# A Mamba layer and a mixture of experts on one core: softplus stages moved into the convolution, shared results a step apart, jobs spread anew, expert weights loaded ahead

## The chip, the core and the metric

One Trainium2 chip, one of its cores. The metric is the time of one execution in device microseconds. TensorE (PE) multiplies and transposes, VectorE (DVE), ScalarE (ACT) and GpSimd (POOL) work element by element, SyncE (SP) issues most DMAs. The engines run by themselves and meet at semaphores, which the kernel sets and waits for by hand.

## The reference

```python
x = _layernorm(x + mamba(x))          # x: 8 sequences of 512 tokens, 512 wide, f32
x = _layernorm(x + moe(x))

# mamba: 1024 inner channels, 16 states, a convolution of 4 taps
xs, res = split(rmsnorm(x) @ W_in)
xs = silu(conv(xs)); dt_r, B, C = split(xs @ W_xp)
delta = softplus(dt_r @ W_dt + b_dt)
h = h * exp(delta * A) + delta * B * xs      # a scan over 512 tokens, for 16 states
y = (sum_n h * C + xs * D) * silu(res);  out = y @ W_out + x

# moe: 8 experts of 352 hidden units, the best 2 of each token, and a shared expert
y = silu(x @ w1[e]) * (x @ w3[e]) @ w2[e]; out = 2.5 * (weighted routed) + shared
```

## The kernel before, in words

The first part, `mamba`, works through 8 sequences (b = 0 to 7) of 32 steps each. A step k takes two blocks of 128 channels (a group of GW = 2) and two states (PAIR = 2): 4 scans over 512 tokens. The blocks change every 8 steps, so 4 groups of 8 steps make up a sequence. In each step

- POOL writes v = du * B for two steps ahead (`inputs`, L463, 128x2048), and multiplies the odd state by C (`weigh_odd`, L471) in 20 of 32 steps. In the other 12 (`ODD_ON_DVE`) DVE does it. The ring of v has 4 places, so `inputs(k + 2)` waits until PE has summed step k - 2 (`turned`).
- ACT writes the decay exp(delta * A) of each scan into one of three PSUM banks (`decay`, L663), one to four scans ahead, and a copy of C for DVE (`copy_c`, L671). In step k the four calls `next_decay(k, 0..3)` stand between other work. Each waits for the scan that frees its bank.
- DVE does four scans (L965) and the multiplications by C (`weigh`, L973).
- PE sums the states by transposing them into PSUM (`sum_states`, L850).

Everything else of the Mamba layer, and the shared expert, is cut into jobs that are hung into these steps by the table `JOBS_AT`: for each step a first half and a second half of (kind, number, sequence offset). PE fills a PSUM bank (`fill`) in the step, ACT or DVE empties it (`consume`) at the end of the step for the first half and in the middle of the next step for the second half. Two banks, 6 and 7, are given to the jobs in turn, so a fill waits until the job two places before it is emptied. The kinds: `xt` transposes the normed input; `u` is a block of xs with its convolution (ACT writes the last tap, L592, DVE adds the three others, L925); `dt`, `bc`, `delta` lead to the softplus; `res` is the gate, `fin` the gated block (DVE, L939), `out` a row tile of the output projection; `x1t`, `h`, `v`, `down` are the shared expert for the sequence before. `down` is its result: ACT copies it to the single tile shared_y (L633) and `give_down` stores it by a DMA on ACT's queue. The next copy waits for that store.

The softplus of a group is made in stages, by tables of steps: `soft_exp` (3 ACT instructions of 128x1024), `soft_log` (2), POOL's `make_lack`, ACT's `clamp_lack` (1), POOL's `make_delta` and `make_du`. `make_su` writes the skip term (2 ACT instructions of 128x512). ACT's stages stood at the end of a step, behind `next_decay(k, 3)`. Steps 13 to 20 are those in which DVE convolves a block.

SP loads B and C for each step from DRAM (b_bc, c_bc), the weights, and x_in, the next sequence's input. x_in also holds x1_t, which `down` reads, so `load_x(b + 1)` waits until PE has filled all `down` of sequence b - 2. SP issues in order: what stands behind a waiting DMA waits as well.

The second part, `moe`, begins when the first has ended. It routes the tokens (a chain of small DVE instructions, each waiting for the one before, `then`), lists them by expert (`tiles_of` on DVE, `list_tokens` on PE), and in between does the shared expert on the KEPT = 4 last row tiles. Then POOL gathers the rows of 71 tiles (L1213), and PE, ACT and DVE work through these. PE begins them when all experts' weights are in (`w_loaded`), `owners` is done (`rows_made`), and the first tile is gathered. POOL's first gather waits for the last kept tile (`y_made`, DVE L1551).

## Time and profile before

| what | value |
|---|---|
| median of 3 runs | 2963.81 us (2962.18 to 2964.71) |
| the profiled execution: its own time | 2964.35 us |
| its span in the profile | 2962.6 us |
| DVE, POOL, PE, ACT busy | 2024.2, 1990.3, 2414.7, 1720.3 us |
| first scan to last scan of `mamba` | 89.3 to 2133.2 us |
| routing and kept tiles | 2166.9 to 2258.0 us |
| the 71 tiles begin | 2270.4 us |

Times in the rows below count from the span's start. The span leaves out 1.7 us around it. The eight sequences begin (first scan, DVE) at 89.34, 337.10, 591.80, 852.20, 1114.33, 1374.13, 1635.97 and 1896.37 us. Sequence 4 (1114.33 to 1374.13) is the one that most rows come from.

### The profile page before, as it was taken

The numbers are of one execution on the slowest core, as the hardware profiler recorded it, in microseconds if no ns is written. First come the engines' busy times: TensorE is split into PE (matmuls) and PEld (weight loads), VectorE is DVE, ScalarE is ACT, GpSimd is POOL, SyncE is SP. The second block draws the span as 40 slices with busy tenths as digits, with TensorE's granted clock in tenths as the row PEclk, the third lists the DMA queues.
The fourth block names the chain that finished last, engine by engine and source line by source line (L and its number), as shares of the span: only waits on it lengthen the run. The fifth ranks groups of instructions, "written<-read, shape, count | busy, mean of one in ns | idle before, by whom it ended". The sixth has DMA issues, their size and how long they took to land. (4 is left out here: it accounts for less than half of the span.)

```text
span 2962.6 us, 31042 instructions
## 1 busy us (share of the span) xinstructions
PE 2414.7 (82%) x9769; PEld 1454.1 (49%) x9769; DVE 2024.2 (68%) x2349; ACT 1720.3 (58%) x2702; POOL 1990.3 (67%) x750
## 2 busy tenths in 40 slices
...
GB/s 121 161 150 161 179 175 152 164 168 191 145 173 174 169 158 163 184 158 171 167 176 154 168 177 167 156 160 184 113 162 239 65 67 68 64 64 65 64 135 298
DMA packets 188606, 446.48 MB, mean 151 GB/s; under 512 B 21784, under 2 KB 21912, under 8 KB 187160
## 3 DMA queue, kind: packets, MB, share of 16 engines
...
## 5 line engine op out<-in xcount | busy, mean ns | idle before, releaser
L965 DVE TENSOR_TENSOR_SCAN v<-ps,v 128x512 f32<-128x512 f32 x1024 | 1200.1, 1206 | 118.6 <-ACT ps L663 99.8
L463 POOL TENSOR_TENSOR v<-du,b_bc 128x2048 f32<-128x2048 f32 x256 | 1160.9, 4539 | 149.8 <-PE ps L850 129.6
L663 ACT ACTIVATE ps<-delta,a_neg 128x512 f32<-128x512 f32 x1024 | 691.0, 690 | 295.5 <-DVE v L965 294.5
L803 PE MATMUL ps<-xn_t,w_in 128*128 128x512 f32 x1024 | 533.7, 671 | 151.2 <-DVE u L925 95.6
L850 PE MATMUL ps<-ident,v 128*128 128x128 f32 x4096 | 555.9, 285 | 85.0 <-POOL v L471 83.0
L850 PEld LDWEIGHTS ps<-ident,v 128*128 128x128 f32 x4096 | 499.2, 148 | 236.4 <-issue 136.8
L1213 POOL DMA_INDIRECT xg<-x_dram,got x71 | 67.5, 951 | 567.1 <-PE moe_ps L1293 476.4
L973 DVE TENSOR_TENSOR v<-v,ps 128x1024 f32<-128x1024 f32 x352 | 420.9, 1196 | 40.2 <-ACT ps L671 40.1
L471 POOL TENSOR_TENSOR v<-v,c_bc 128x1024 f32<-128x1024 f32 x160 | 377.7, 2361 | 59.9 <-DVE v L965 59.7
L803 PEld LDWEIGHTS ps<-xn_t,w_in 128*128 128x128 f32 x1024 | 211.2, 217 | 402.6 <-issue 241.0
L1302 PE MATMUL moe_ps<-w,xt 128*128 (+1 forms) x1200 | 373.9, 465 | 1.8 <-ACT xt L1391 1.5
L1302 PEld LDWEIGHTS moe_ps<-w,xt 128*128 128x128 f32 x1200 | 225.4, 193 | 117.2 <-issue 6.5
L1535 DVE TENSOR_TENSOR gated<-moe_ps,act_h 128x352 f32<-128x352 f32 x75 | 39.3, 525 | 348.2 <-ACT act_h L1397 348.2
L671 ACT ACTIVATE ps<-c_bc 128x512 f32<-128x512 f32 x352 | 211.1, 600 | 94.7 <-DVE v L973 86.3
L839 PE MATMUL ps<-w_out,sres 128*128 128x512 f32 x512 | 235.7, 605 | 18.5 <-DVE acc L949 17.7
L1397 ACT ACTIVATE act_h<-moe_ps 128x352 f32<-128x352 f32 x75 | 34.8, 464 | 348.5 <-PE moe_ps L1302 348.5
L925 DVE SCALAR_TENSOR_TENSOR u<-ps,conv_w,u 128x511 f32<-128x511 f32 (+2 forms) x192 | 143.7, 748 | 119.7 <-ACT u L592 115.1
L1316 PE MATMUL moe_ps<-w,gt 128*128 (+3 forms) x450 | 205.9, 593 | 1.8 <-DVE gt L1544 1.8
L822 PE MATMUL ps<-x_in,w_f 128*128 128x512 f32 x336 | 153.9, 601 | 3.4 <-ACT sres L615 2.5
L839 PEld LDWEIGHTS ps<-w_out,sres 128*128 128x128 f32 x512 | 94.7, 195 | 117.1 <-issue 96.3
L1543 DVE COPY gt<-moe_ps 128x256 f32<-128x256 f32 x75 | 31.8, 424 | 168.1 <-PE moe_ps L1308 168.1
L1422 ACT ACTIVATE y<-moe_ps 128x512 f32<-128x512 f32 x71 | 42.4, 597 | 142.2 <-PE moe_ps L1316 142.2
...
## 6 DMA issues: line engine op xcount, KB each, us to landing
b_bc<-bc_rows_dram SPq DMA_DIRECT2D x256, 512.0 KB, 4.5
c_bc<-bc_rows_dram SPq DMA_DIRECT2D x512, 256.0 KB, 3.9
w_in<-w_in_dram SPq DMA_DIRECT2D x128, 256.0 KB, 2.9
...
x_in<-x_dram SPq DMA_DIRECT2D x8, 1024.0 KB, 7.6
acc<-x_dram SPq DMA_DIRECT2D x8, 1024.0 KB, 8.0
```

What stands on the lines that cost most here:

```text
L463: pool.tensor_tensor(v[:, k % RING_V], du[:, GW * g:GW * (g + 1)].unsqueeze(2).to_broadcast(each), b_bc[:, k % RING_BC].unsqueeze(1).to_br ...
L471: pool.tensor_tensor(h, h, c_bc[:, k % RING_BC, 1].unsqueeze(1).to_broadcast([P, GW, L]), ALU.mult).then_inc(odd_weighed, 1)
L663: act.activation(da_ps[s % RING_DA][:], delta[:, blk], ACT.Exp, scale=a_neg[:, blk, state:state + 1]).then_inc(da_made, 1)
L671: act.activation(c_ps[:], c_bc[:, k % RING_BC, n], ACT.Copy).then_inc(c_copied, 1)
L803: last = pe.matmul(bank[:], w_in[:, n % W_RING, c], xn_t[:, c, :], start=c == 0, stop=c == KC - 1)
L822: last = pe.matmul(bank[:], w_f[:, n % F_RING, c], x1_t[:, c], start=c == 0, stop=c == KC - 1)
L839: last = pe.matmul(bank[:], sres[:, g * GB + j, tt * P:(tt + 1) * P], w_out[:, g * GB + j], start=j == 0, stop=j == GB - 1)
L850: return pe.matmul(y_ps[tt // 2][:, (tt % 2 * GW + j) * P:(tt % 2 * GW + j + 1) * P], src[:, tt * P:(tt + 1) * P], ident[:], is_transpose= ...
L965: dve.tensor_tensor_scan(h, da_ps[s % RING_DA][:], h, 0.0, ALU.mult, ALU.add).then_inc(scanned, 1)
L973: dve.tensor_tensor(h, h, c_ps[:].unsqueeze(1).to_broadcast([P, GW, L]), ALU.mult).then_inc(weighed, 1)
L1302: last_mm = pe.matmul(out[:, 0:HID], xt[:, 0, c], w13[:, e, c, lo:lo + HID], start=c == 0, stop=c == KC - 1)
L1316: last_mm = pe.matmul(y_ps[:], gt[0:hi - lo, n], w2[0:hi - lo, e, n], start=n == 0, stop=n == len(HC) - 1)
```

## The change

1. The job table is spread anew. `down` 1, 2, 3 move from (31, first), (0, first), (0, second) to (31, second), (0, second), (1, second), so the four results stand one step apart. `fin` 0 and 1 go from steps 13 and 14 to 10 and 12, `x1t` 3 from 12 to 13, `delta` 6 and 7 from 8 to 6 and 7, `v` 0 and 1, `res` 0 and 1, `fin` 4 and 5 change places in steps 25 to 27. `SCALE_AT`, `SKIP_AT` and `LAYERNORM_AT` move by a step or two.
2. In steps 13 to 19 (`CONV_STEPS`) ACT's softplus stages and `make_su` stand behind the second decay and ahead of the third.
3. In `moe`, SP issues the loads of three kept rows, then all experts' weights, then the fourth kept row. Before, kept rows and weights took turns.
4. In `moe`, loops over the 8 experts of 32 or 71 elements become single DVE instructions of 256 or 568 elements.

```diff
 JOBS_AT = {
-    0: ((("down", 2, -2),), (("down", 3, -2),)),
-    1: ((("fin", 6, -1), ("fin", 7, -1)), ()),
+    0: ((), (("down", 2, -2),)),
+    1: ((("fin", 6, -1), ("fin", 7, -1)), (("down", 3, -2),)),
...
-    8: ((("res", 6, 0),), (("delta", 6, 0), ("delta", 7, 0))),
+    8: ((("res", 6, 0),), ()),
...
-    25: ((("res", 0, 1),), (("v", 0, -1),)),
-    26: ((("res", 1, 1),), (("fin", 4, 0), ("fin", 5, 0))),
-    27: ((("v", 1, -1),), ()),
+    25: ((("v", 0, -1),), ()),
+    26: ((("res", 0, 1),), (("v", 1, -1),)),
+    27: ((("res", 1, 1),), (("fin", 4, 0), ("fin", 5, 0))),
...
-SKIP_AT = {3: (1, 0), 13: (2, 0), 17: (3, 0), 26: (0, 1)}
+SKIP_AT = {3: (1, 0), 15: (2, 0), 18: (3, 0), 26: (0, 1)}
+
+CONV_STEPS = range(13, 20)
...
                     next_decay(k, 1)
                     silus(b, k, 1, past, last)
+                    if k in CONV_STEPS:
+                        stages(b, k, last)
                     if k > 0:
                         give_down(b, jobs_at(k - 1, 1, past, last))
+                    elif not first:
+                        give_down(b - 1, jobs_at(STEPS - 1, 1, past - 1, False))
                     next_decay(k, 2)
...
+            for n in range(KEPT_RING):
+                load_kept(n)
+            for n in range(E):
+                sp.dma_start(w13[:, n], t["w13"][n]).then_inc(w_loaded, 16)
+                sp.dma_start(w2[:, n], t["w2"][n]).then_inc(w_loaded, 16)
+            for n in range(KEPT_RING, KEPT):
+                load_kept(n)
...
             for c in range(TOPK):
-                for e in range(E):
-                    then(dve.tensor_scalar(hot[:, c, e], chosen[:, c], float(e), None, ALU.is_equal))
+                then(dve.tensor_tensor(hot[:, c], chosen[:, c].unsqueeze(1).to_broadcast(each),
+                                       slot[:, 0:E].unsqueeze(2).to_broadcast(each), ALU.is_equal))
...
-            for e in range(E):
-                then(dve.scalar_tensor_tensor(place[:, e], route_ps[:, e * NT:(e + 1) * NT], starts[:, e:e + 1], base[:, e],
-                                              ALU.add, ALU.add))
+            then(dve.tensor_tensor(base[:], base[:], starts[:].unsqueeze(2).to_broadcast(each), ALU.add))
+            then(dve.tensor_tensor(place[:], route_ps[:, 0:E * NT].rearrange("p (e i) -> p e i", e=E), base[:], ALU.add))
...
-                for e in range(E):
-                    then(dve.tensor_scalar(past[:, e], slot[:], ends[:, e:e + 1], None, ALU.is_ge))
+                slots = [P, E, MOE_TILES]
+                then(dve.tensor_tensor(past[:], slot[:].unsqueeze(1).to_broadcast(slots), ends[:].unsqueeze(2).to_broadcast(slots), ALU.is_ge))
```

On ACT, steps 13 to 15 of a sequence, from the tap of step 13 (`u<-ps`) to that of step 15. Before:

```order
L592 ACTIVATE u<-ps,conv_b,conv_w 128x512
L663 ACTIVATE ps<-delta,a_neg 128x512 x2
L671 ACTIVATE ps<-c_bc 128x512
L663 ACTIVATE ps<-delta,a_neg 128x512
L542 ACTIVATE soft_e<-du 128x1024
L544 ACTIVATE du<-soft_e 128x1024
L546 ACTIVATE du<-du 128x1024
L567 ACTIVATE su<-u,skip 128x512 x2
L663 ACTIVATE ps<-delta,a_neg 128x512
L592 ACTIVATE u<-ps,conv_b,conv_w 128x512
```

With the change:

```order
L594 ACTIVATE u<-ps,conv_b,conv_w 128x512
L665 ACTIVATE ps<-delta,a_neg 128x512
L544 ACTIVATE soft_e<-du 128x1024
L546 ACTIVATE du<-soft_e 128x1024
L548 ACTIVATE du<-du 128x1024
L665 ACTIVATE ps<-delta,a_neg 128x512
L673 ACTIVATE ps<-c_bc 128x512
L621 ACTIVATE x_in<-ps 128x4x128
L665 ACTIVATE ps<-delta,a_neg 128x512 x2
L594 ACTIVATE u<-ps,conv_b,conv_w 128x512
```

The three instructions of `soft_exp` went from just ahead of the next tap to just behind this one, `make_su` went two steps on, and the copy of `x1t` 3 came in.

On ACT, steps 31 and 0, from the first shared result (`shared_y`) on; y_t is `take_y`. Before:

```order
L633 ACTIVATE shared_y<-ps 128x512
L663 ACTIVATE ps<-delta,a_neg 128x512
L641 DMA out_dram<-shared_y 128x512
L663 ACTIVATE ps<-delta,a_neg 128x512
L671 ACTIVATE ps<-c_bc 128x512
L633 ACTIVATE shared_y<-ps 128x512
L663 ACTIVATE ps<-delta,a_neg 128x512
L641 DMA out_dram<-shared_y 128x512
L552 ACTIVATE soft_ln<-du 128x1024
L554 ACTIVATE soft_ln<-soft_ln 128x1024
L663 ACTIVATE ps<-delta,a_neg 128x512
L671 ACTIVATE ps<-c_bc 128x512
```

With the change:

```order
L643 DMA out_dram<-shared_y 128x512
L665 ACTIVATE ps<-delta,a_neg 128x512
L673 ACTIVATE ps<-c_bc 128x512
L665 ACTIVATE ps<-delta,a_neg 128x512
L554 ACTIVATE soft_ln<-du 128x1024
L556 ACTIVATE soft_ln<-soft_ln 128x1024
L665 ACTIVATE ps<-delta,a_neg 128x512
L673 ACTIVATE ps<-c_bc 128x512
L635 ACTIVATE shared_y<-ps 128x512
L665 ACTIVATE ps<-delta,a_neg 128x512
L643 DMA out_dram<-shared_y 128x512
```

Between a store and the next copy to shared_y there were two instructions, and now there are seven.

On SP, in `moe`: w are the weights of an expert (w13, then w2), xg the kept rows. Before, from the shared expert's weights on:

```order
L1140 DMA w<-w_dram 128x2816
L1141 DMA w<-w_dram 128x1536
L1152 DMA xg<-x_dram 128x512
L1154 DMA w<-w_dram 128x2816
L1155 DMA w<-w_dram 128x1536
L1152 DMA xg<-x_dram 128x512
```

With the change:

```order
L1150 DMA w<-w_dram 128x2816
L1151 DMA w<-w_dram 128x1536
L1160 DMA xg<-x_dram 128x512 x3
L1165 DMA w<-w_dram 128x2816
L1166 DMA w<-w_dram 128x1536
```

After the last row before, two more kept rows and seven more experts follow, one of the kept rows behind a wait for `y_made`. With the change all eight experts follow at once, and that kept row stands behind them.

## Rows read from the trace of the kernel before

**Rows 1.** Windows, stages of sequences 1 and 4: stretch, its length, each engine's busy time.

```profile
337.10:361.55 24.45, 19.52 (x92) 15.39 (x93) 23.04 (x24) 20.88 (x28) 23.36 (x7) 0.79 0.59 196
1114.33:1144.75 30.42, 24.70 (x122) 17.36 (x121) 23.18 (x24) 22.19 (x31) 23.75 (x8) 0.89 0.56 196
1144.75:1216.09 71.34, 55.22 (x253) 34.88 (x252) 63.85 (x65) 61.65 (x116) 71.03 (x27) 0.90 0.52 163
1216.09:1298.29 82.20, 66.86 (x259) 37.47 (x259) 68.15 (x72) 54.11 (x74) 66.47 (x21) 0.94 0.55 173
1298.29:1374.13 75.84, 73.78 (x309) 41.28 (x308) 71.36 (x68) 57.68 (x88) 69.41 (x21) 1.00 0.50 158
```

**Rows 2.** Windows, step 13 to step 21 of sequences 0 to 6: the sum.

```profile
sum 576.92, PE 467.18 PEld 263.13 DVE 477.04 ACT 374.58 POOL 465.12; mean PE 66.74 PEld 37.59 DVE 68.15 ACT 53.51 POOL 66.45
```

**Rows 3.** Windows, first scan to POOL's sixth `inputs`, sequences 2 to 7.

```profile
sum 186.68, PE 149.60 PEld 104.91 DVE 140.40 ACT 134.05 POOL 142.26; mean PE 24.93 PEld 17.48 DVE 23.40 ACT 22.34 POOL 23.71
```

**Rows 4.** Timeline of DVE, steps 13 to 19 of sequence 4: start, length, idle before.

```profile
1220.35 2.32 DVE L925 SCALAR_TENSOR_TENSOR u<-ps,conv_w,u 128x511 f32<-128x511 f32 x3 [1.93 <-ACT u L592]
...
1225.96 0.66 DVE L939 TENSOR_TENSOR sres<-ps,sres 128x512 f32<-128x512 f32 x1
...
1232.46 2.31 DVE L925 SCALAR_TENSOR_TENSOR u<-ps,conv_w,u 128x511 f32<-128x511 f32 x3 [3.60 <-ACT u L592]
...
1261.79 2.32 DVE L925 SCALAR_TENSOR_TENSOR u<-ps,conv_w,u 128x511 f32<-128x511 f32 x3 [1.76 <-ACT u L592]
...
1274.38 2.32 DVE L925 SCALAR_TENSOR_TENSOR u<-ps,conv_w,u 128x511 f32<-128x511 f32 x3 [3.22 <-ACT u L592]
...
1283.24 2.31 DVE L925 SCALAR_TENSOR_TENSOR u<-ps,conv_w,u 128x511 f32<-128x511 f32 x3 [0.34 <-ACT u L592]
```

**Rows 5.** Timeline of ACT, steps 13 and 14 of sequence 4.

```profile
1226.70 1.04 ACT L542 ACTIVATE soft_e<-du 128x1024 f32<-128x1024 f32 x1
...
1229.83 1.32 ACT L567 ACTIVATE su<-u,skip 128x512 f32<-128x512 f32 x2
...
1235.94 0.69 ACT L663 ACTIVATE ps<-delta,a_neg 128x512 f32<-128x512 f32 x1 [2.94 <-DVE v L965]
```

**Rows 6.** Timeline of POOL, step 15 of sequence 4.

```profile
1241.65 4.54 POOL L463 TENSOR_TENSOR v<-du,b_bc 128x2048 f32<-128x2048 f32 x1 [5.26 <-PE ps L850]
```

**Rows 7.** Timeline of ACT, step 1 of sequence 4.

```profile
1131.32 0.60 ACT L633 ACTIVATE shared_y<-ps 128x512 f32<-128x512 f32 x1 [4.54 <-DMA out_dram<-shared_y]
```

**Rows 8.** The page's DMA issues: count, size, us to landing.

```profile
x_in<-x_dram SPq DMA_DIRECT2D x8, 1024.0 KB, 7.6
```

**Rows 9.** Timeline of DVE, step 26 of sequence 4.

```profile
1337.55 0.69 DVE L935 TENSOR_TENSOR gated_t<-ps,gated_t 128x512 f32<-128x512 f32 x1 [1.19 <-PE ps L822]
```

**Rows 10.** Timeline of PE, start of the 71 tiles.

```profile
2270.39 1.11 PE L1293 MATMUL moe_ps<-identity,xg 128*128 128x128 f32 x4 [12.38 <-DMA w<-w_dram]
```

**Rows 11.** Timeline of POOL, the first gather.

```profile
2260.50 1.19 POOL L1213 DMA_INDIRECT xg<-x_dram,got  x1 [89.78 <-DVE y L1551]
```

**Rows 12.** Line L1213, the gathers.

```profile
DMA to landing us min/median/max: 3.1/3.3/7.5
```

**Rows 13.** Line L1154, weight loads: duration ns, first and last start us.

```profile
L1154 SPq DMA_DIRECT2D w<-w_dram x8: 432/455/648, 2175.7 to 2239.8; - x8
```

**Rows 14.** Groups of DVE, 2187.9 to 2260 us: busy us, mean ns, idle before.

```profile
L1517 DVE TENSOR_TENSOR past<-list_tile,slot 128x568 f32<-128x568 f32 x4 | 3.0, 742 | 0.0
L1474 DVE TENSOR_SCALAR hot<-chosen 128x32 f32<-128x32 f32 x16 | 2.9, 181 | 0.6
...
L1526 DVE TENSOR_SCALAR past<-slot,ends 128x71 f32<-128x71 f32 x8 | 2.0, 256 | 0.2
L1495 DVE SCALAR_TENSOR_TENSOR place<-moe_ps,starts,base 128x32 f32<-128x32 f32 x8 | 2.0, 250 | 0.3
L1489 DVE TENSOR_SCALAR place<-edge,size 128x32 f32<-128x32 f32 x8 | 1.9, 242 | 0.3
...
L1498 DVE TENSOR_TENSOR hot<-hot,place 128x256 f32<-128x256 f32 x2 | 0.8, 425 | 0.1
```

More of the change, by code:

```diff
@@ L43 @@
     5: ((("out", 7, -1),), ()),
-    6: ((("res", 4, 0),), ()),
-    7: ((("res", 5, 0),), ()),
-    8: ((("res", 6, 0),), (("delta", 6, 0), ("delta", 7, 0))),
+    6: ((("res", 4, 0),), (("delta", 6, 0),)),
+    7: ((("res", 5, 0),), (("delta", 7, 0),)),
+    8: ((("res", 6, 0),), ()),
     9: ((("res", 7, 0),), (("xt", 0, 1),)),
-    10: ((("xt", 1, 1),), (("xt", 2, 1),)),
[1 row of a table added]
     11: ((("xt", 3, 1),), (("x1t", 0, -1), ("x1t", 1, -1))),
-    12: ((("x1t", 2, -1), ("x1t", 3, -1)), (("u", 0, 1),)),
-    13: ((("fin", 0, 0),), (("u", 1, 1),)),
-    14: ((("fin", 1, 0),), (("u", 2, 1),)),
[3 rows of a table added]
     15: ((("h", 0, -1),), (("u", 3, 1),)),
@@ L68 @@
     30: ((("v", 2, -1),), (("down", 0, -1),)),
-    31: ((("down", 1, -1),), ()),
+    31: ((), (("down", 1, -1),)),
 }
@@ L76 @@
            "x1t": TT, "h": 3, "v": 3, "down": TT}
-LOAD_X_AT, SQUARE_AT, X_ROOT_AT, SCALE_AT = 1, 3, 4, 6
+LOAD_X_AT, SQUARE_AT, X_ROOT_AT, SCALE_AT = 1, 3, 4, 7
 SILU_U_AT = {(17, 0): 0, (20, 1): 1}
@@ L93 @@
 MEANS_AT, LN_ROOT_AT = 6, 6
-LAYERNORM_AT = {7: (0, 1), 11: (2, 3)}
+LAYERNORM_AT = {8: (0, 1), 10: (2, 3)}
 LOAD_F_AT = {8: (0, 1, 2), 16: (3,), 17: (4,), 18: (5,)}
@@ L679, in take_y, with stages @@
                     act.activation(y_t[:, 2 * n:2 * n + 2], y_ps[n][:].rearrange("p (i d) -> p i d", i=2), ACT.Copy).then_inc(y_taken, 1)
+            def stages(b, k, last):
+                for g, d in stage_at(CLAMP_AT, k, last):
+                    clamp_lack(b + d, g)
+                for g, d in stage_at(EXP_AT, k, last):
+                    soft_exp(b + d, g)
+                for g, d in stage_at(LN_AT, k, last):
+                    soft_log(b + d, g)
+                for g, d in stage_at(SKIP_AT, k, last):
+                    make_su(b + d, g)
             def silus(b, k, place, past, last):
```

30 lines of the change are left out of this document (10 added, 20 removed), and 4 rows, old and new, of the table JOBS_AT.

## The prediction

> **What bounds the kernel now.** I read the page's busy shares first. They are an average over stages with different limits, so I asked for windows and cut each sequence at four marks: its first scan, the start of POOL's sixth `inputs` (dbu 5), the first scan of step 13, and that of step 21. Sequence 4 gives 30.4 + 71.3 + 82.2 + 75.8 us [rows 1]. Over the four DVE is busy 226.5 and POOL 230.7 of 259.8 us. The reader should look at who is full in each row. From dbu 5 to step 13 POOL is busy 71.0 of 71.3 us: POOL is the bound, and DVE's waits there (7.5 us idle) cost nothing, since the scans of step 13 start when POOL has written their input. In the three others nobody is full. From step 13 to 21 DVE is busy 68.2 and POOL 66.5 of 82.2 us; from step 21 on DVE 71.4 of 75.8; in the first stretch POOL 23.8 and DVE 23.2 of 30.4.
>
> The timeline of DVE from step 13 says what it waits for: ACT's last tap, by 1.93, 3.60, 1.76 and 3.22 us, against 0.34 in a step where ACT has nothing else to do [rows 4]. The timeline of ACT shows why: in step 13 the three instructions of `soft_exp` and `make_su` run from 1226.70 to 1231.15, ahead of the tap that DVE needs, and afterwards ACT sits idle for 2.94 us behind the tap while DVE convolves [rows 5]. In the first stretch ACT waits 4.54 us for the store of a shared result [rows 7], holding up decays, copies of C and `fin` 7's bank. Sequence 1 has no shared results in its first two steps and takes 24.5 instead of 30.4 us [rows 1].
>
> In `moe` I followed PE back from the first of the 71 tiles: it is idle for 12.38 us until the last weights land [rows 10].
>
> **The change, part by part.**
>
> *Stages in the convolution steps.* Stages of 3.2 (exp), 2.1, 1.1 us and 1.3 us (`make_su`) [rows 5] (the two between by 1.05 us for each instruction of 128x1024) move into the 2.94 us hole. The decay behind them feeds the second scan of the next step, more than 3 us away, so even the exp's 0.3 us overhang is free; if that cover were gone, each stage would cost its own length, as today. I lay the steps out with rows' durations. Step 13: `x1t` 3 is no longer ahead of u 0's bank, so PE fills u 0 about 1 us sooner: 1.93 falls to 0.9. Step 14: 3.60 to 0.34, 3.3 gained, as u 2 also has a bank that is free early. Step 17: `clamp_lack` leaves, `take_y` (1.1) stays ahead of the decay: 0.95 gained of 1.76. Step 18: `make_su` leaves, the two table loads and silus of step 17 stay: 1.25 of 3.22. `fin` 0 and 1 (0.58 of pitch each) leave steps 13 and 14 for 10 and 12, where POOL is the bound: 1.2. Together 1.0 + 3.3 + 0.95 + 1.25 + 1.2 = 7.7 us a sequence, or 576.9 us for seven [rows 2] less 54.
>
> Does POOL let it through? POOL's own work from 13 to 21 is 66.5 us and DVE's would be 67, in 74.7. POOL now idles 5.26 us in step 15, waiting for PE to sum step 13 [rows 6], which stood behind u 2's matmuls, and those behind a convolution that was late. That wait goes. `clamp_lack` in step 16 needs POOL's `make_lack`; by the layout this ends some 3.8 us before ACT asks. Between dbu 5 and 13 I give nothing: `delta` 6 and 7, `SCALE_AT` and `LAYERNORM_AT` shrink waits of ACT and DVE beside a full POOL.
>
> *Shared results a step apart.* Each store now has seven instructions of ACT and about 6 us to land in. Bounds for first scan to dbu 5: 24.5 us, as in sequence 1, and the average now, 186.7 / 6 = 31.1 [rows 3]. I take 26. The reason for not taking 24.5: `down` 3 moves from the first step to the second half of step 1, behind `fin` 6 in its bank, and is filled at about 17 us after the sequence's first scan, instead of 11. `load_x` waits for it in SP's queue. Behind it stand the C of step 4 and the B of step 5. They wait for ACT's copy at about 20 us anyway, but x_in needs some 7 us to land [rows 8], until 24, and B lands 1.5 to 2 us behind it. So 6 x 26 = 156, 31 us less. The last stretch keeps its length up to there: `down` 1 in step 0 finds its store landed long ago.
>
> *Steps 25 to 27.* v 0 is filled a half step earlier and emptied at the end of step 25, so its wait of 1.19 us [rows 9] goes; v 1 will wait some 0.4 in step 27. 0.7 us in six sequences, 4 us. POOL gets to `inputs(28)` 3.5 us sooner, which is slack, as DVE is dense from there to step 0.
>
> *Routing on DVE.* 16 instructions at 0.215 us of pitch (181 ns and the gap) become 2 of 256 elements. Such an instruction is not in the trace with both operands broadcast; the nearest is L1498, 0.425 [rows 14]. I take it, with bounds of 0.3 and 0.75 (the 568-element one). 16 x 0.215 - 2 x 0.46 = 2.5. The 8 at 0.242 and the 8 at 0.250 become 1 and 2: 8 x 0.276 - 0.46 = 1.7, 8 x 0.286 - 0.92 = 1.4. All are on the chain to the lists, 5.7 us. By the bounds it would be 6.3 or 4.0. `owners`: 8 x 0.29 become one at 0.74 [rows 14], 1.6 us, off the path once the kept tile's sum no longer waits behind it.
> The Trainium skill ("VectorE: DVE Perf Modes", section "Mode 2×_2P — use both read ports for one tensor") says that f32 `tensor_scalar` in SBUF makes two results a cycle and `tensor_tensor` one, which speaks against this edit. At its 0.96 GHz that is an estimate of 0.13 us more per instruction of 256 elements, 0.7 us in all, and the 5.7 would have been 6.4 without it; the row of 0.425 us has it inside.
>
> *Weights ahead.* Before, only three experts were loaded by then, and the five others waited behind the fourth kept row until 2235.7, landing at 2270.4 [rows 10, 13]: 34.7 us for five, 6.9 us each. Eight, issued from 2179 on, need 55 us at that rate, until 2234, long before use. Next late is the gather. Kept tiles end at 2258.0 on PE, 2252.3 with the 5.7. Its sum needs 0.7, POOL starts 0.9 after (2253.9 against 2260.50 [rows 11]), and 3.3 us later, at most 7.5 [rows 12], the rows are there: 2257.4 against 2270.4, 13 us. With 7.5 it would be 9.
>
> *Sum.* 54 + 31 + 4 + 13 = 102 us. The profiled execution took 2964.35 us (1.7 outside its span), 0.5 over the median of the runs. 2964.35 - 102 = 2862.
>
> **The rivals.**
>
> *B and x_in do not collide* (0.15): first scan to dbu 5 comes to 24.5 as in sequence 1, and PE is granted its higher clock level, 2.4 GHz, more of the time, as in the 75.8 us stretch (1.00 against 0.94 and 0.90 [rows 1]). 9 us more for the first, some 1 us a sequence for the second: 2845. Against it: PE's order puts `down` 3 behind `fin` 6.
>
> *A new wait takes half of the convolution's gain* (0.2): each u fill waits for the convolution before it, 3.6 us warm and 5.3 after idling, and in step 14 there is only about 1.4 us to spare; or POOL's `turned` waits come back, since POOL and DVE have only 8 us a sequence each to spare. Half of 54: 2889.
>
> *Slower than before* (0.02): SP's queue. `load_x` blocks SP until `down` 3 is filled, with B of step 5 behind it. Each us that dbu 5 comes later than 26 costs 6. It decides at 17 us, dbu 5 at 43 us after the first scan: x_in would have to be issued at 34 instead of 17. For it: nothing but the order in the queue; against: PE's fill of `down` 3 waits for nothing later than `fin` 6.
>
> *The change does nothing* (0.01): if DVE's idle time were all POOL's, the time would stay within 0.2%. 7.5 us of ACT's lateness in step 13 to 18 beside an idle POOL says no.
>
> The forecast itself, 2852 to 2876, has 0.6. The rest, 0.02, lies beyond the half-gain case.
>
> **How the numbers follow.** A measurement of this kernel tells 0.2% (6 us) from no change. All cases but two are faster: 0.97, 0.01 the same, 0.02 slower. The range takes in the quicker rival and most of the half-gain one: 2840 to 2888.
>
> **What would show it in the new profile.** First scan to dbu 5 near 26 us, POOL's sixth `inputs` ended by the DMA of b_bc. dbu 5 to step 13 unchanged at 71.3. Step 13 to 21 near 74.7, the waits for L592's tap (now L594) at most 2 us, none above 0.4 in step 14, and POOL's wait of 5.26 gone. No wait above 1 us for the store of shared_y, against 4.54 [rows 7]. PE's wait at the first tile ended by the gather, not by w. It would be wrong if POOL's idle time showed up in the 71.3, if the clamp in step 16 waited for POOL, or if the pitch of the 71 tiles moved.

## The result and the profile after

| | before | after |
|---|---|---|
| time, median | 2963.36 us (4 runs, 2962.18 to 2964.71) | 2871.51 us (4 runs, 2867.11 to 2876.25) |
| ratio, 95% interval | | 0.9693, 0.9677 to 0.9708 |
| profiled execution: span, granted clock | 2962.6 us, 0.912 | 2870.7 us, 0.918 |
| end of the last scan | 2133.16 us | 2054.30 us |

The change is worth 92 us of the 102 forecast, and the time lies in the range. The Mamba part gave 78.9 us (89 forecast), `moe` 13.0 (13 forecast). First the stages of sequence 4 and the two sums, as windows of the changed kernel: stretch, length, busy time of PE, PEld, DVE, ACT and POOL, granted clock, DMA share, GB/s. They answer [rows 1 to 3].

```profile
1074.43:1104.03 29.60, 26.87 (x122) 17.79 (x121) 25.93 (x26) 23.76 (x34) 23.02 (x7) 0.88 0.55 196
1104.03:1175.35 71.32, 54.55 (x252) 36.31 (x251) 62.88 (x64) 60.48 (x113) 71.00 (x27) 0.88 0.50 163
1175.35:1250.26 74.91, 64.68 (x255) 36.64 (x254) 66.97 (x69) 54.08 (x73) 66.35 (x21) 0.95 0.58 190
1250.26:1325.11 74.85, 73.38 (x315) 41.73 (x314) 71.38 (x69) 57.68 (x88) 70.12 (x21) 1.00 0.48 163
...
sum 527.43, PE 450.32 PEld 254.01 DVE 468.86 ACT 376.12 POOL 464.61; mean PE 64.33 PEld 36.29 DVE 66.98 ACT 53.73 POOL 66.37
...
sum 162.13, PE 144.66 PEld 95.03 DVE 148.08 ACT 138.03 POOL 138.24; mean PE 24.11 PEld 15.84 DVE 24.68 ACT 23.01 POOL 23.04
```

The first sum is step 13 to 21 in sequences 0 to 6: 576.9 became 527.4, 49.5 gained of 54. The second is first scan to dbu 5 in sequences 2 to 7: 186.7 became 162.1, 24.6 gained of 31. dbu 5 to step 13 stayed at 71.3 beside a full POOL, and the last stretch, from step 21 on, became 1.0 us shorter in each of six sequences (0.7 forecast). The sequence shown is the worst of the six in its first stretch, and that is the subject below.

The timeline of DVE, steps 13, 14, 17 and 18 of sequence 4, with the wait for ACT's tap (now L594), answers [rows 4]:

```profile
1179.40 2.32 DVE L935 SCALAR_TENSOR_TENSOR u<-ps,conv_w,u 128x511 f32<-128x511 f32 x3 [1.72 <-ACT u L594]
...
1187.67 2.31 DVE L935 SCALAR_TENSOR_TENSOR u<-ps,conv_w,u 128x511 f32<-128x511 f32 x3 [0.34 <-ACT u L594]
...
1215.09 2.32 DVE L935 SCALAR_TENSOR_TENSOR u<-ps,conv_w,u 128x511 f32<-128x511 f32 x3 [0.81 <-ACT u L594]
...
1226.35 2.32 DVE L935 SCALAR_TENSOR_TENSOR u<-ps,conv_w,u 128x511 f32<-128x511 f32 x3 [1.90 <-ACT u L594]
```

3.60, 1.76 and 3.22 us became 0.34, 0.81 and 1.90, as laid out. Only step 13 did not follow: 1.93 became 1.72, where 0.9 was expected. The timeline of POOL shows that its 5.26 us of waiting in step 15 [rows 6] is 1.61 now, in step 16, and how dbu 4 and dbu 5 of sequence 4 wait:

```profile
1095.37 4.53 POOL L465 TENSOR_TENSOR v<-du,b_bc 128x2048 f32<-128x2048 f32 x1 [2.45 <-PE ps L860]
1104.03 4.55 POOL L465 TENSOR_TENSOR v<-du,b_bc 128x2048 f32<-128x2048 f32 x1 [4.14 <-DMA b_bc<-bc_rows_dram]
...
1204.11 4.55 POOL L465 TENSOR_TENSOR v<-du,b_bc 128x2048 f32<-128x2048 f32 x1 [1.61 <-PE ps L860]
```

The timeline of ACT: the wait for a shared result's store, 4.54 us in [rows 7], is 1.12.

```profile
1085.41 0.60 ACT L635 ACTIVATE shared_y<-ps 128x512 f32<-128x512 f32 x1 [1.12 <-DMA out_dram<-shared_y]
```

In `moe` PE's wait at the first tile is ended by the gather and no longer by w [rows 10]; the eight experts' weights are all issued by 2118.2 us, 56 us before POOL issues the first gather (2174.12):

```profile
2178.38 1.09 PE L1306 MATMUL moe_ps<-identity,xg 128*128 128x128 f32 x4 [5.91 <-DMA xg<-x_dram,got]
```

```profile
L1166 SPq DMA_DIRECT2D w<-w_dram x8: 432/710/4184, 2100.5 to 2118.2; - x8
```

The groups of DVE there (busy us, mean ns, idle) answer [rows 14]: the instruction of 256 elements with both operands broadcast took 0.425 us, the value taken, and the one of 568 elements 0.736.

```profile
L1538 DVE TENSOR_TENSOR past<-slot,ends 128x568 f32<-128x568 f32 x1 | 0.7, 736 | 0.0
...
L1487 DVE TENSOR_TENSOR hot<-chosen,slot 128x256 f32<-128x256 f32 x1 | 0.4, 425 | 0.0
```

Two steps are left to explain: the 0.8 us that step 13 did not give, and the 26 us of the first stretch, which came out at 27.0 on average.

### The profile page after: what moved, and what is told of

It reads as the page before. It is cut to its first block and busy times, and to the rows that moved or that the text cites. A ratio compares the mean times of both kernels' runs of the same rounds, so it can differ in the third digit from the quotient of the medians.

```text
span 2870.7 us, 31008 instructions
## 1 busy us (share of the span) xinstructions
PE 2393.0 (83%) x9769; PEld 1449.5 (50%) x9769; DVE 2020.9 (70%) x2315; ACT 1720.1 (60%) x2702; POOL 1989.8 (69%) x750
## 5 line engine op out<-in xcount | busy, mean ns | idle before, releaser
L860 PE MATMUL ps<-ident,v 128*128 128x128 f32 x4096 | 562.5, 288 | 101.9 <-POOL v L473 99.0
L813 PE MATMUL ps<-xn_t,w_in 128*128 128x512 f32 x1024 | 505.2, 641 | 96.3 <-DVE u L935 62.7
L473 POOL TENSOR_TENSOR v<-v,c_bc 128x1024 f32<-128x1024 f32 x160 | 377.6, 2360 | 49.5 <-DVE v L975 49.5
L813 PEld LDWEIGHTS ps<-xn_t,w_in 128*128 128x128 f32 x1024 | 200.8, 207 | 320.7 <-issue 218.7
L673 ACT ACTIVATE ps<-c_bc 128x512 f32<-128x512 f32 x352 | 210.1, 597 | 97.1 <-DVE v L983 89.2
## 6 DMA issues: line engine op xcount, KB each, us to landing
w<-w_dram SPq DMA_DIRECT2D x9, 1408.0 KB, 19.5
```

Source lines behind the costliest of these rows:

```text
L473: pool.tensor_tensor(h, h, c_bc[:, k % RING_BC, 1].unsqueeze(1).to_broadcast([P, GW, L]), ALU.mult).then_inc(odd_weighed, 1)
L673: act.activation(c_ps[:], c_bc[:, k % RING_BC, n], ACT.Copy).then_inc(c_copied, 1)
L813: last = pe.matmul(bank[:], w_in[:, n % W_RING, c], xn_t[:, c, :], start=c == 0, stop=c == KC - 1)
L860: return pe.matmul(y_ps[tt // 2][:, (tt % 2 * GW + j) * P:(tt % 2 * GW + j + 1) * P], src[:, tt * P:(tt + 1) * P], ident[:], is_transpose= ...
```

## The experiments

| kernel | median us | its before | ratio, 95% interval |
|---|---|---|---|
| 1 stages only | 2932.44 | 2964.45 | 0.9891, 0.9876 to 0.9906 |
| 2 shared results only | 2943.69 | 2964.45 | 0.9932, 0.9916 to 0.9947 |
| 3 `moe` only | 2949.66 | 2964.45 | 0.9953, 0.9939 to 0.9966 |
| 4 changed, x_in later | 2866.85 | 2964.45 | 0.9667, 0.9654 to 0.9680 |
| 5 4 and B ahead of C | 2863.42 | 2963.90 | 0.9653, 0.9640 to 0.9667 |
| 6 changed, `fin` 1 in step 11 | 2867.03 | 2963.90 | 0.9673, 0.9660 to 0.9686 |
| 7 5 and 6 together | 2844.79 | 2963.90 | 0.9597, 0.9584 to 0.9610 |
| 8 moved jobs only | 2950.84 | 2963.90 | 0.9956, 0.9940 to 0.9972 |
| 9 routing only | 2958.24 | 2964.18 | 0.9978, 0.9967 to 0.9988 |
| 10 weights only | 2957.48 | 2964.18 | 0.9978, 0.9967 to 0.9988 |
| 11 4 and 6 together | 2860.37 | 2964.18 | 0.9658, 0.9644 to 0.9671 |
| 12 changed, down 2 filled twice | 2867.19 | 2963.57 | 0.9680, 0.9667 to 0.9693 |

The intervals of the changed kernel and of 4, 6 and 12 overlap, and so do those of 4 and 5: differences of 3 to 5 us between them are read from medians and are not clear of noise by themselves. The windows come from one profiled execution of each kernel. Executions of one kernel lie up to 13.5 us apart (2858.59 to 2872.11 in 5, of which the profiled one is the slowest), so a window's gain need not equal that of the medians.

**1. The stages alone**, on the kernel before:

```diff
+CONV_STEPS = range(13, 20)
+                    if k in CONV_STEPS:
+                        stages(b, k, last)
...
+                    if k not in CONV_STEPS:
+                        stages(b, k, last)
```

> The kernel before, with one part of the change: in steps 13 to 19 ACT does exp, log, clamp and su ahead of the third decay (CONV_STEPS); the jobs' table, the shared results and moe are as before. My layout gives 3.3 us in step 14, nothing in step 13 (x1t 3 is still ahead of u 0's bank, and fin 0 and 1 stay), 0.8 to 0.95 in step 17 (where su still is, now ahead of the decay too, so perhaps also the 1.3 of su there), and nothing in step 18: 4.1 to 5.5 us a sequence, 7 of them, 29 to 38 us, so 2925 to 2934. Rival (a wait by POOL or PE takes the place of ACT's): half of that, 2944 or more. If the jobs' table carried the gain of the change, this would lie within 10 us of 2963.

Measured: 32.0 us, inside the 29 to 38 expected. Step 13 to 21 sums to 542.4, 34.6 less. Its DVE timeline, steps 13, 14 and 18 (in 17 it waits 0.81):

```profile
1201.69 2.32 DVE L933 SCALAR_TENSOR_TENSOR u<-ps,conv_w,u 128x511 f32<-128x511 f32 x3 [1.90 <-ACT u L594]
1210.55 2.32 DVE L933 SCALAR_TENSOR_TENSOR u<-ps,conv_w,u 128x511 f32<-128x511 f32 x3 [0.34 <-ACT u L594]
...
1251.06 2.32 DVE L933 SCALAR_TENSOR_TENSOR u<-ps,conv_w,u 128x511 f32<-128x511 f32 x3 [2.41 <-ACT u L594]
```

The 3.3 of step 14 and the 0.95 of step 17 belong to this edit alone; 0.8 of step 18's 1.3 comes along, since `make_su` now stands ahead of a decay.

**2. The shared results alone**, on the kernel before:

```diff
-    0: ((("down", 2, -2),), (("down", 3, -2),)),
-    1: ((("fin", 6, -1), ("fin", 7, -1)), ()),
+    0: ((), (("down", 2, -2),)),
+    1: ((("fin", 6, -1), ("fin", 7, -1)), (("down", 3, -2),)),
...
-    31: ((("down", 1, -1),), ()),
+    31: ((), (("down", 1, -1),)),
```

> The kernel before, with one part of the change: the four shared results a step apart (down 1 and 2 in second halves, down 3 behind fin 6), convolution steps and moe as before. First scan to dbu 5 before: 31.1 us on average in sequences 2 to 7. With the whole change it was 27.0. If these rows alone account for that, this kernel gives 27.0 here too, 25 us in six sequences, 2939. Rival: the store of down 1 beside the loads of b and c is what made fin 7 late in the changed kernel, and it does not depend on the rest, so the same 27; a third reading, that the other moved jobs (v 1 at step 26, fin 4 and 5 at 27) gave part of it, gives 28 to 29 here, and 2945 to 2950.

Measured: 20.8 us, where 25 were expected. First scan to dbu 5 takes 26.7 us on average (160.0 in six, 26.7 less than before), and step 13 to 21 took 3.6 back (580.5 against 576.9): these rows carry that whole stretch, and the other moved jobs give nothing in it. The third reading falls. The six fall in two classes: 25.5 to 25.8 in three, 27.5 to 27.9 in three.

**3, 9 and 10. `moe`, its routing, its weights**, each on the kernel before:

```diff
-                for e in range(E):
-                    then(dve.tensor_scalar(hot[:, c, e], chosen[:, c], float(e), None, ALU.is_equal))
+                then(dve.tensor_tensor(hot[:, c], chosen[:, c].unsqueeze(1).to_broadcast(each),
+                                       slot[:, 0:E].unsqueeze(2).to_broadcast(each), ALU.is_equal))
...
+            for n in range(KEPT_RING):
+                load_kept(n)
+            for n in range(E):
+                sp.dma_start(w13[:, n], t["w13"][n]).then_inc(w_loaded, 16)
```

> The mamba of the kernel before and the moe of the changed one. Predicted 13 us: 5.7 by the routing's chain on DVE and the rest by the weights no longer ending PE's wait; 2950. Rival: the changed kernel's earlier mamba left the DMA queues or the clock in another state, and the moe as such is worth less: 2953 to 2957.

> The kernel before, with only the edits of moe's routing on DVE (the lists and owners), the weights in their old order in SP's queue. Prediction's term: 5.7 us, since the fourth kept row, behind which the weights stand, also comes earlier by as much: 2958. The instructions that take the place of the sixteen and of the eights: 0.425 us each taken, bounds 0.3 and 0.75. Rival: PE's first tile waits for the last weights, whose time does not depend on the routing: no change, 2964.

> The kernel before, with only the weights issued ahead of the later kept rows. Prediction's term: the wait of 12.38 us for w falls to the wait for the first gather, 13 us less the 5.7 of the routing: 7.3 us, 2956.5. Rival: eight experts' weights side by side with the kept rows make the kept tiles late, and the gather, which POOL issues behind the last kept tile's sum, comes no earlier: 3 us or less, 2961.

Measured: 14.8, 5.9 and 6.7 us. The traces split it more finely. PE's first tile in 3, 9 and 10:

```profile
2255.21 1.08 PE L1296 MATMUL moe_ps<-identity,xg 128*128 128x128 f32 x4 [6.03 <-DMA xg<-x_dram,got]
```

```profile
2265.19 1.12 PE L1293 MATMUL moe_ps<-identity,xg 128*128 128x128 f32 x4 [12.29 <-DMA w<-w_dram]
```

```profile
2264.40 1.09 PE L1296 MATMUL moe_ps<-identity,xg 128*128 128x128 f32 x4 [6.73 <-DMA xg<-x_dram,got]
```

Less the end of the last scan in each trace (2131.14, 2134.82, 2132.80) that is 124.1, 130.4 and 131.6 us, against 137.2 before (2270.39 less 2133.16): 13.1, 6.9 and 5.6 gained, where 13, 5.7 and 7.3 were forecast. They add to within 0.6, and the rivals of the three runs fall: with the routing alone PE still waits 12.3 us for w, but all of it comes 6.9 us earlier.

**8. The moved jobs alone**, on the kernel before:

```diff
-    10: ((("xt", 1, 1),), (("xt", 2, 1),)),
+    10: ((("xt", 1, 1), ("fin", 0, 0)), (("xt", 2, 1),)),
...
-    12: ((("x1t", 2, -1), ("x1t", 3, -1)), (("u", 0, 1),)),
-    13: ((("fin", 0, 0),), (("u", 1, 1),)),
+    12: ((("x1t", 2, -1), ("fin", 1, 0)), (("u", 0, 1),)),
+    13: ((("x1t", 3, -1),), (("u", 1, 1),)),
...
-SKIP_AT = {3: (1, 0), 13: (2, 0), 17: (3, 0), 26: (0, 1)}
+SKIP_AT = {3: (1, 0), 15: (2, 0), 18: (3, 0), 26: (0, 1)}
```

> The kernel before, with only the moved jobs: fin 0 and 1, x1t 3, res 0 and 1, v 0 and 1, fin 4 and 5, delta 6 and 7, su to steps 15 and 18, scale and layernorm; no CONV_STEPS, no shared results moved, moe as before. The three other parts measured alone gave 32.0, 20.8 and 14.8 us, 67.6 of the 92.9 of the whole change, so 25 us are left. If the parts add, this kernel takes 2939. My prediction's own terms for these jobs are 1.2 (fin 0 and 1) and 1.0 (u 0, of which 0.2 was seen) in step 13 to 21 and 0.7 behind it, some 2.1 to 2.9 a sequence, plus 1.3 for su out of step 13, whose tap is then late by 1.3 less in step 14: 3.4 to 4.2, 7 times, 24 to 29 us: 2935 to 2940. Rival: the jobs alone are worth little because su at the end of steps 15 and 18 makes the taps of 16 and 19 late (no hole there without CONV_STEPS), and the rest of the gain is an interaction: 2950 or more.

Measured: 13.1 us, where 24 to 29 were expected: 2950.8 is the rival's number, 2950 or more. Its reason is seen in part: behind the `make_su` of step 15 DVE waits 0.90 us for the tap of step 16 in sequence 4, where it waited 0.29 before. But step 15 is longer too, 10.3 instead of 9.7 us, and that is ahead of it. In step 13 to 21 the moved jobs are worth 14.1 us (562.8 in seven sequences). With 34.6 of run 1 that makes 48.7 of the 49.5: in this stretch the parts add. Behind step 21 they do not. There the jobs alone lost 1.0 us in all where the whole change gained 6.0: step 23 takes 7.4 to 7.6 instead of 6.1 us in five of the six sequences. These 7 us are most of the 11 by which the four parts (32.0 + 20.8 + 14.8 + 13.1 = 80.7) miss the whole. Why PE is late in step 23 without the others' edits was not tried.

**4. x_in one step later**, on the changed kernel: `LOAD_X_AT` 2 instead of 1.

> The changed kernel, with x_in issued one step later (LOAD_X_AT 2), so that SP issues it behind the C of step 4 and the B of step 5. My theory for the 27.0 us from first scan to dbu 5 (26 predicted) is that x_in, the B of step 5, the C's and the store of down 1 land together. With x_in behind them B lands in about 3 us less, dbu 5 comes at 24.4 as in sequence 1, 2.6 us less in six sequences: 15 us, 2856. Rival 1: what is late is fin 7 (ACT's wait for the store of down 1), which x_in's place does not touch: no change, 2871. Rival 2: x_in lands too late for the squares that ACT does in step 3 and blocks ACT: slower by 1 to 3 us a sequence, 2880 to 2890.

Measured: 4.7 us better than the changed kernel, by medians of different batches, where 15 were expected. First scan to dbu 5 sums to 155.5, 25.9 each, 6.6 less, and step 13 to 21 took 3.5 back (531.0 against 527.4). The 6.6 lie in sequences 4 to 6 alone (2.5, 2.2 and 1.9 us). Sequences 2, 3 and 7 kept their length to 0.1 us, so x_in's place costs nothing there. In 4 and 6 the granted clock is as low as in the changed kernel (0.87 and 0.93, against 0.88 and 0.94), in 5 it is 1.00. In sequence 4 POOL's wait of 4.14 us for B is 1.34 here:

```profile
1096.70 4.54 POOL L465 TENSOR_TENSOR v<-du,b_bc 128x2048 f32<-128x2048 f32 x1 [2.69 <-PE ps L860]
1102.58 4.54 POOL L465 TENSOR_TENSOR v<-du,b_bc 128x2048 f32<-128x2048 f32 x1 [1.34 <-DMA b_bc<-bc_rows_dram]
```

The 2.69 us ahead of it, POOL's wait for PE (2.45 in the changed kernel), stayed. A collision of DMAs does not explain that.

**12. PE kept busy**, on the changed kernel:

```diff
                 if kind == "down":
                     pe.wait_ge(taken["v"], 3 * (b + 1))
+                    if i == 2:
+                        for n, (lo, hi) in enumerate(HC):
+                            pe.matmul(bank[:], gated[...], w_down[...], start=n == 0, stop=n == len(HC) - 1)
```

> The changed kernel, in which PE does the three products of down 2 twice (the first time for nothing, then again from a fresh start), 2.7 us of work ahead of the two waits of 1.15 and 1.54 us in step 1. In the changed kernel sequences 2, 3 and 7 had a granted clock of 1.00 from first scan to dbu 5 and took 25.7, 26.3 and 25.3 us; in sequences 4, 5 and 6 it was 0.88, 0.94 and 0.94 (0.50 behind those waits) and they took 29.6, 27.7 and 27.6. My theory: PE idles, the clock falls, and down 3 with what stands behind it is filled at half speed. ACT's copy of down 2 waits for a store until 3 us after the fill, so the extra work is hidden, and PE idles less: clock 1.00 in all, 25.3 to 26.3 us in sequences 4 to 6 too, 8 us less, 2863 to 2864. Rival 1: it was the store of down 1 and the crowded queues, the clock only went with it: more PE work ahead of fin 6 then only delays, no change or up to 1.6 us a sequence slower, 2871 to 2880. Rival 2: the clock still falls now and then: between the two.

This is the run that decides. It adds 2.7 us of useless work to PE in every sequence, and the kernel is 4.3 us faster by the medians. That is half of the 8 expected, and by the time alone the second rival (2864 to 2871) is not excluded for the executions without a profile. The windows of first scan to dbu 5, sequences 2 to 7, of the changed kernel (sequence 4 stands above) and of this one:

```profile
577.56:603.30 25.74, 23.04 (x117) 14.95 (x116) 24.32 (x25) 22.75 (x33) 23.01 (x7) 1.00 0.65 224
825.60:851.88 26.28, 22.93 (x117) 14.87 (x116) 24.22 (x25) 22.66 (x32) 23.09 (x7) 1.00 0.65 217
...
1325.11:1352.78 27.67, 24.87 (x117) 16.36 (x116) 25.11 (x25) 23.25 (x33) 23.05 (x8) 0.94 0.59 207
1574.07:1601.65 27.58, 24.39 (x116) 16.35 (x115) 24.64 (x25) 22.94 (x33) 23.04 (x7) 0.94 0.61 205
1822.94:1848.20 25.26, 22.56 (x116) 14.72 (x115) 23.84 (x24) 22.66 (x32) 23.03 (x8) 1.00 0.53 186
```

```profile
1072.75:1098.53 25.78, 25.11 (x122) 15.87 (x121) 24.01 (x24) 22.66 (x32) 22.98 (x7) 1.00 0.70 222
...
1567.71:1593.68 25.97, 25.49 (x123) 16.06 (x122) 24.40 (x25) 22.83 (x33) 22.97 (x7) 1.00 0.64 221
```

The reader should look at the granted clock, third column from the end, beside the length. In the changed kernel 1.00 goes with 25.3 to 26.3 us, 0.94 with 27.6 and 27.7, 0.88 with 29.6. Here it is 1.00 in all six, and they take 25.5 to 26.1, 154.8 in all: 7.3 less, and 25.8 each, where the prediction said 26. Of the 7.3 us 7.2 come from sequences 4 to 6; sequences 2, 3 and 7, which had the full clock already, kept their length to 0.3 us. The stores and loads stand in the same order in both kernels, so the first rival falls. The timeline of PE tells how, step 1 of sequence 4 in the changed kernel and in this one:

```profile
1079.53 2.74 PE L836 MATMUL ps<-w_down,gated_t 128*128 128x512 f32 x6
...
1083.86 0.63 PE L844 MATMUL ps<-ident,y_t 128*128 128x128 f32 x4 [1.15 <-ACT y_t L681]
1086.07 1.11 PE L844 MATMUL ps<-ident,y_t 128*128 128x128 f32 x4 [1.58 <-ACT shared_y L635]
1086.97 1.91 PE L860 MATMUL ps<-ident,su 128*128 128x128 f32 x8
...
1090.38 3.52 PE L836 MATMUL ps<-w_down,gated_t 128*128 128x512 f32 x6
```

```profile
1084.70 0.66 PE L847 MATMUL ps<-ident,y_t 128*128 128x128 f32 x4 [0.68 <-ACT shared_y L635]
1085.20 1.04 PE L863 MATMUL ps<-ident,su 128*128 128x128 f32 x8
...
1086.94 2.74 PE L839 MATMUL ps<-w_down,gated_t 128*128 128x512 f32 x6
```

PE waits 1.15 and 1.58 us there; behind that a sum of eight takes 1.91 us instead of 1.04. The two sequences begin at 1074.43 and 1072.75, so `down` 3 is filled from 16.0 to 19.5 us after the first scan there, and from 14.2 to 16.9 here, 2.5 us sooner. The wait is not all that it takes for the clock to fall: in sequence 2 of the changed kernel PE waited 1.15 and 1.54 us, in sequence 3 even 1.15 and 2.20, and the sum behind took 1.04 us in both. The rows of sequence 2:

```profile
589.16 0.65 PE L844 MATMUL ps<-ident,y_t 128*128 128x128 f32 x4 [1.54 <-ACT shared_y L635]
589.65 1.04 PE L860 MATMUL ps<-ident,su 128*128 128x128 f32 x8
```

SP's timeline shows x_in issued behind `down` 3, in sequence 4 of the changed kernel at 1094.38, 19.9 us after the first scan, and in run 12 at 1090.16, 17.4 after it, the "about 17" of the prediction. The first four rows are of the changed kernel, sequences 4 and 2, with the B of step 5 (b_bc) behind x_in; the last one is of run 12:

```profile
1094.38 0.38 SPq L288 DMA_DIRECT2D x_in<-x_dram  x1
1095.35 0.43 SPq L331 DMA_DIRECT2D b_bc<-bc_rows_dram  x1
...
594.66 0.38 SPq L288 DMA_DIRECT2D x_in<-x_dram  x1
597.58 0.43 SPq L331 DMA_DIRECT2D b_bc<-bc_rows_dram  x1
```

```profile
1090.16 0.38 SPq L288 DMA_DIRECT2D x_in<-x_dram  x1
```

This is how the late fill reaches POOL. B is issued 20.0 to 20.9 us after the first scan in all six sequences of the changed kernel. Where x_in went 2.9 us ahead of it, dbu 5 starts 5.7 and 5.6 us behind B's issue (sequences 2 and 3). Where x_in went 1.0 to 1.3 us ahead, it starts 8.7, 7.6 and 7.1 us behind it (sequences 4 to 6). Sequence 7 has no x_in, and there it is 5.2 us; in run 12, sequence 4, it is 5.4. So runs 4 and 12 take away two links of one chain, and their 6.6 and 7.3 us are largely the same microseconds. No run has both edits.

The Trainium skill ("TensorE: Matmul & The Clock Gate", section "What's actually happening") says that the throttled clock is PE's default and activity releases it. The traces agree as far as they go: half the speed stands behind the two waits in sequences 4 to 6, and full speed where the extra products fill one of them.

**6. `fin` 1 in step 11**, on the changed kernel:

```diff
-    11: ((("xt", 3, 1),), (("x1t", 0, -1), ("x1t", 1, -1))),
-    12: ((("x1t", 2, -1), ("fin", 1, 0)), (("u", 0, 1),)),
+    11: ((("xt", 3, 1), ("fin", 1, 0)), (("x1t", 0, -1), ("x1t", 1, -1))),
+    12: ((("x1t", 2, -1),), (("u", 0, 1),)),
```

> The changed kernel, with fin 1 in step 11 and not in step 12. My theory for step 13 (1.0 us predicted, 0.2 seen): what x1t 3 left free ahead of u 0's bank fin 1 took, 0.8 us of PE ahead of the sum and of u 0. Without it PE fills u 0 0.8 us sooner, step 13 to 21 shrinks by 0.8 in seven sequences: 5.6 us, 2866. Rival: u 0's tap is late because of ACT's or POOL's order (PE waits 2.75 us for POOL just before): no change, 2871.

Measured: 4.5 us by the medians; step 13 to 21 sums to 521.8, 5.6 less than 527.4. That this is the expected sum to the tenth is luck, for by sequence the gain goes from 1.8 us to a loss of 0.7, and step 13 takes 8.6 to 10.5 us. What stood ahead of u 0 in the changed kernel is to be seen in PE's timeline of step 12 of sequence 4:

```profile
1170.81 1.97 PE L860 MATMUL ps<-ident,v 128*128 128x128 f32 x8 [2.75 <-POOL v L473]
...
1173.42 0.82 PE L844 MATMUL ps<-ident,y_t 128*128 128x128 f32 x4
...
1174.95 3.60 PE L813 MATMUL ps<-xn_t,w_in 128*128 128x512 f32 x8
```

The 0.82 us is `fin` 1. It took the place from which `x1t` 3 had been removed.

**5. B ahead of C**, on the kernel of 4:

```diff
+                    if k + B_LOAD_LEAD < STEPS:
+                        load_b(b, k + B_LOAD_LEAD, first)
...
                     for n in range(PAIR):
                         ahead = k + C_LOAD_LEAD[n]
...
-                        if n == 0:
-                            if k + B_LOAD_LEAD < STEPS:
-                                load_b(b, k + B_LOAD_LEAD, first)
```

> The kernel of the run with x_in one step later, and SP issues the B of a step ahead of its C's. In that run the B of step 5 stood in SP's queue behind the C of step 4 until 20.0 to 20.7 us after the first scan, though its place was free at 16.2, when POOL's fourth inputs ended, and POOL then waited for it 1.06, 2.99, 1.34, 2.49, 0.97 and 2.20 us in sequences 2 to 7. Theory: these 11.0 us, and 1.2 in sequence 1, go; first scan to dbu 5 comes to 23.0 to 25.7, 24.0 on average; 2867 less 12, 2855. Rival 1: behind B stands PE's emptying of v's buffer (DVE is late there too, behind ACT's table loads and silu), so that only half goes, 2861. Rival 2: with B earlier the C of each step is later by 0.4 us or more everywhere and ACT's copies are late: 2870 or more.

Measured: 3.4 us better than 4 by the medians, not 12; the profiled execution is the slowest of its five. The wait for B is gone in all sequences, and first scan to dbu 5 sums to 147.9, 7.6 less. But step 13 to 21 grew from 531.0 to 540.6: five of seven sequences take 77.9 to 78.4 us there. None of this run's rivals had named that. In them the clock falls ahead of u 3. PE's timeline in sequence 4, one of the five, and in sequence 3, one of the two others:

```profile
1194.27 6.64 PE L812 MATMUL ps<-xn_t,w_in 128*128 128x512 f32 x8 [3.43 <-DVE u L934]
...
949.23 3.70 PE L812 MATMUL ps<-xn_t,w_in 128*128 128x512 f32 x8 [2.77 <-DVE u L934]
```

The window around the first of them:

```profile
1194.50:1199.50 5.00, 5.00 (x6) 1.95 (x7) 5.00 (x5) 3.15 (x5) 2.17 (x1) 0.50 0.10 34
```

The granted clock is 0.50, the lower level of 1.2 GHz. The same eight products take 6.64 instead of 3.70 us, the tap of step 16 is late, and the next ones too. That the longer wait of PE brought the clock down is read from these rows, and no run varied it alone.

**7. B ahead of C, x_in later, `fin` 1 in step 11**:

> The last two edits together: B ahead of C with x_in a step later, and fin 1 in step 11. If both theories hold, they act in different stretches and add: 2855 less 5.6, about 2850. If fin 1's does not, this run equals the one with B first.

Measured: 2844.79 us, ratio to before 0.9597 (0.9584 to 0.9610), the fastest version, 26.7 us below the changed kernel where 21 were expected. First scan to dbu 5 sums to 144.5, step 13 to 21 to 519.4. Windows of steps 12 and 13 of sequences 2 and 5 of this kernel, and below them of sequence 4 of the changed one:

```profile
663.03:671.18 8.15, 5.63 (x34) 4.20 (x35) 5.69 (x7) 5.64 (x11) 8.15 (x4) 1.00 0.38 128
671.18:679.47 8.29, 6.94 (x32) 3.83 (x30) 7.88 (x9) 6.61 (x9) 8.29 (x3) 1.00 0.89 290
...
1394.07:1402.24 8.17, 5.65 (x30) 4.86 (x31) 5.69 (x7) 5.66 (x11) 8.17 (x4) 0.79 0.43 126
1402.24:1411.66 9.42, 8.38 (x35) 4.76 (x34) 7.88 (x9) 6.69 (x9) 9.42 (x4) 1.00 0.86 284
```

```profile
1166.24:1175.35 9.11, 5.63 (x29) 5.03 (x30) 6.39 (x7) 5.96 (x12) 9.11 (x4) 0.63 0.35 117
1175.35:1185.01 9.66, 8.62 (x36) 4.95 (x35) 7.87 (x8) 6.68 (x9) 9.66 (x4) 1.00 0.81 269
```

Step 13 takes 8.3 us behind a step 12 at full clock (three of the seven sequences), 9.2 to 9.7 behind one at 0.58 to 0.81. In the changed kernel step 12 has 0.62 to 0.81 in all seven, and step 13 takes 9.7 to 11.1. The clock and the length go together here, but this run changes three things at once and does not separate them.

**11. x_in later and `fin` 1 in step 11, without B**:

> The changed kernel with x_in a step later and fin 1 in step 11, but C ahead of B as before. With x_in later alone 2866.9 was measured, with fin 1 alone 2867.0, against 2871.5; with B ahead of C on top of x_in's place 2863.4, and all three 2844.8. The gain of all three is larger than the sum of its parts (26.7 against 4.7 + 4.5 + 3.4 = 12.6). My theory: B ahead of C alone brings step 13 earlier against fin 1, PE then idles longer ahead of u 3 and its clock falls (0.50 in that stretch), which costs 3.4 us a sequence in steps 13 to 20; fin 1 in step 11 takes that away. So B's own worth is 1.6 to 2.0 us a sequence and shows only beside fin 1, and this kernel, without B's edit, gives the sum of its two: 2862. Rival: x_in's place and fin 1 interact as well, and this kernel lies at 2855 or below.

Measured: 2860.4 (2862 expected), 11.1 us below the changed kernel, against 4.7 + 4.5 = 9.2: these two add. B's edit is then worth 15.6 us on top (7 against 11), and only 3.4 without `fin` 1's (5 against 4). The two profiled executions of 7 and 11 lie 11.0 us apart, and 10.0 of these are in first scan to dbu 5 (154.5 to 144.5). In step 13 to 21 B's edit adds 9.6 us without `fin` 1's (531.0 to 540.6) and takes off 1.8 beside it (521.2 to 519.4): that is the interaction.

## Why the prediction was right, and where it missed

- **Stages in the convolution steps**: the waits of steps 14, 17 and 18 came out right to 0.1 us, and run 1 shows the edit alone carrying 34.6 of the 49.5. POOL let it through, as argued.
- **Step 13 was wrong**: "PE fills u 0 about 1 us sooner: 1.93 falls to 0.9". It fell to 1.72. `fin` 1, which the prediction credited in step 14 and costed at nothing in step 12, stood in that very place, with 0.82 us. Run 6 gave back 5.6 us in seven sequences. What is left above that goes with the clock behind PE's wait of 2.75 us for POOL (windows of run 7), which no run shows by itself. In seven sequences step 13 went from 75.9 to 70.7 us, 5.2 gained where the prediction's terms for it (1.0 and 0.58) make 11.1. Step 15 (9.73 us before, 9.34 after), to which I gave nothing, returned 2.6. With small changes in the other steps that leaves the 4.5 missing of 54. Of these 4.5, 3.0 lie in sequences 2 and 3, whose step 13 takes 10.8 and 11.1 us at a granted clock of 0.96 and 0.93, against 9.7 to 9.9 in the others.
- **Start of the sequence**: the mechanism was right, the step "`down` 3 ... is filled at about 17 us after the sequence's first scan" held in sequences 2 and 3 (x_in issued at 17.1 and 17.7), which took 25.7 and 26.3 us. In sequences 4 to 6 it was issued at 19.9, 18.8 and 19.2. I had PE's durations from rows at full clock and no term for what its idling of 2.7 us can do to them. Run 12 took 2.1 of the 2.7 us away and gave 25.8 on average. The average of 27.0 hides this: 26 holds in the three sequences at full clock and fails by 1.6 to 3.6 us in the three others. The second of PE's two waits comes from the store of a shared result, for which the prediction expected no wait above 1 us. In the changed kernel ACT still waits 1.1 to 1.7 us for it in step 1 of sequences 2 to 7, and PE with it.
- **The first rival** named both things, x_in's collision with B and the higher clock, and took them as two gains on top of 26 us. They are one chain: the low clock makes `down` 3 late, this puts x_in right ahead of B, and B lands late. Run 4 cuts it behind `down` 3 and gains 6.6 us in six sequences, run 12 ahead of it and gains 7.3, both in sequences 4 to 6. In the changed kernel 26 already needs the full clock, and neither run comes to the rival's 24.5; only with B ahead of C does the stretch get below that on average (144.5 in six, 24.1 each, run 7).
- **The half-gain rival** did not come about in this kernel, but in run 5, by the place it named: u's fill behind the convolution before it, with too little to spare, at half clock. Step 13 to 21 is 9.6 us longer there than in run 4.
- **Steps 25 to 27**: 6.0 for 4. The whole change has it, the jobs alone do not (run 8); not settled.
- **`moe`**: 13.0 for 13, from 6.9 for 5.7 (routing) and 5.6 for 7.3 (weights). That the sum came out is luck, as one term was too small and the other too large. Why the routing had 1.2 more and the weights 1.7 less is not settled. PE's first tile began 4.3 us after POOL had issued the gather at 2174.12, inside the 3.3 to 7.5 of [rows 12]. (In the prediction's sum, 2253.9 and 3.3 make 2257.2 and not 2257.4; this does not change the 13.) The page of the Trainium skill that the prediction names ("VectorE: DVE Perf Modes", section "Mode 2×_2P — use both read ports for one tensor") says that `tensor_scalar` can make two results a cycle and `tensor_tensor` cannot. The traces agree: from 256 to 568 elements the two-operand instruction grows from 0.425 to 0.736 us, 1.0 ns an element, and `tensor_scalar` from 32 to 71 elements grows from 242 to 256 ns [rows 14], under 0.4 ns an element. The edit won all the same, by the number of instructions.

Of the 10 us missing in Mamba, 4.5 lie in step 13 to 21, 6.4 in first scan to dbu 5, 1.6 in the prologue (the first scan at 89.34 before and 90.91 after; over the traces of all runs it lies between 89.2 and 90.9), less the 2 more of steps 25 to 27.
